# Segment sums of z and z times x as one matmul of 132 columns, with two copies and two stores per segment

## The chip, the cores and the metric

The kernel runs on one core of one Trainium2 chip. The metric is the device time of one execution in microseconds (us), the median of several runs. Engines are named TensorE (PE), VectorE (DVE), ScalarE (ACT), GpSimd (POOL) and SyncE (SP); SP issues DMAs and does no arithmetic.

## The reference, cut to what matters

A graph of 12500 nodes with 64 channels has 412500 edges sorted by destination. Three averaging layers and a layer norm give `x`. Then each edge computes a flux, and the fluxes are summed by destination:

```python
fs = _mlp(x_send, flux_...); fr = _mlp(x_recv, flux_...)
flux_send = einsum('ecd,ed->ec', fs.reshape(n_e, c, 2), nvec)
flux_recv = einsum('ecd,ed->ec', fr.reshape(n_e, c, 2), nvec)
a_ws = _mlp((x_send + x_recv) * 0.5, a_Wh, ...)      # three relu layers, a linear one, a layer norm
flux = 0.5 * (flux_send + flux_recv) - 0.5 * a_ws * (x_send - x_recv)
agg = segment_sum(flux, dst, num_segments=N)
return _layernorm(x + agg)
```

Only `a_ws` needs work for each edge. Its normalised value is z times a factor of the edge; summed over the edges of a destination it enters once alone and once times the sender's x. So the edge pass has to give, for each node, sums of z and of z times x, beside the sums of the flux parts and of the sender's x.

## The kernel before, in words

The program builds an adjacency, runs three averaging layers, computes the per-node parts (`node_rows`), then runs `edge_pass` (line 1356) and `finish` (line 1680). The change lies in `edge_pass`.

`edge_pass` walks 403 steps (HS). A step is a chunk of 1024 edges (HE), held as 8 tiles (TL) of 128 edges, and has two segments, u = 0 and u = 1, of 4 tiles each. The destinations of a segment lie in a window of 32 nodes (NW) that starts at `base_of(s)`. Every engine has its own program and its own order; semaphores tie them together. An engine's program for one step of the loop works on chunks of different age, so the stages overlap:

- GpSimd (line 1469): waits for the edge table `et` of the chunk and for the buffer, then issues 8 indirect gathers, one per tile, of node rows into `rows` (a ring of 8 chunks).
- ScalarE: copies the gathered y (`take_y`), then the relus of three older chunks, then z from PSUM and its squares (`squares`, chunk h-4), then for chunk h-5 the copies of both segments' sums out of PSUM (`take`, line 1590), then the square root for chunk h-4 (`root`).
- VectorE: selection matrices for the new chunk (`spread`, lines 1644 to 1651), which need `et` and `near`; z times x, the sum of squares and the scaled selection for an old chunk (`scale`).
- TensorE: transposes (`turn`), two layers, the last layer, then `sums` for chunk h-4. In `sums`, the PSUM tile of a segment has four strips of 32 partitions, 66 columns (W6) wide: strip 0 takes two flux products per tile, strip 1 the sender's x, strip 2 z, strip 3 z times x. That is 5 matmuls per tile. Then the last segment's sums are carried over: where the new window starts at a node inside the old one, four matmuls with one output row (line 1535) add that node's partial sums. They need the copy of the segment before, so line 1532 waits for it.
- SyncE (line 1439): its queue carries in each step the store of segment u = 0 of the chunk 8 steps back, the load of `et`, of `near`, of two blocks `yd`, and the store of u = 1. Windows overlap, and a later store must overwrite an earlier one, so a store waits (line 1434) until all stores before it have landed; it also waits for the copy (line 1429).

The semaphores that the steps touch are `seg_made` (a segment's matmuls are done), `seg_out` (its copy is done), `stored` (stores landed, 16 for each DMA) and `et_in`. `finish` reads the sums `ACC` with four parts of 66 for each node; it is not changed.

Of the kernel before, what the change touches and what calls it, by code (L numbers as in the profile page):

```python
# [34 lines left out]
ACT = mybir.ActivationFunctionType  # L35
AX = mybir.AxisListType.X

P = 128
N = 12500
# [8 lines left out]
NP = P * J  # L48
# [26 lines left out]
TL = HE // P  # L75
HS = -(-E // HE)
SUB = HE // 2
SUBS = 2 * HS
# [3 lines left out]
NW = 32  # L82
WK = 3 * NW
RB = 8
W6 = C + 2
W5 = 2 * C + 2 * W6
X_Y, X_F0, X_F1 = C, 2 * C, 2 * C + W6
# [1268 lines left out]
def edge_pass(nc, T5, Y3, ET, NEAR16, BASE, BASE_F, ACC, ident, eps_col, aWh, abh, aWo, abo):  # L1356
# [3 lines left out]
    with semaphores(nc) as sem_, ExitStack() as ctx:  # L1360
        sem = lambda name: sem_(f"edge_{name}")
        sb = lambda name, shape, dt=F32: ctx.enter_context(nc.sbuf_tensor(f"edge_{name}", shape, dt))
# [6 lines left out]
        sel = sb("sel", [P, RB, 3, TL, NW])  # L1369
        sel_r = sb("sel_r", [P, 2, TL, NW])  # L1370
        yc = sb("yc", [P, 2, TL, C])
        hT = [sb(f"h{i}", [P, 2, 4 * P]) for i in range(3)]
        z, zx = sb("z", [P, 2, TL, W6]), sb("zx", [P, 2, TL, W6])
        sq = sb("sq", [P, TL, C])
        ssq = sb("ssq", [P, 2, TL])
        seg = sb("seg", [P, RB, W6])
        base_i = sb("base_i", [1, SUBS + 2], I32)
        base_f = sb("base_f", [P, SUBS + 2])
        gap = sb("gap", [P, SUBS])
        edge_of = sb("edge_of", [P, SUBS, 4])  # L1380
        edge_now = sb("edge_now", [P, 2, 2, 4])
        in_quad = sb("in_quad", [P, 4])
        ramp = sb("ramp", [P, NW])
        thirds, part_id = sb("thirds", [P, NW]), sb("part_id", [P, 1])
        node_of = sb("node_of", [P, 1])
# [22 lines left out]
        @block.sync  # L1408
        def _(sp):
            L = sems["loaded"]  # L1410
            sp.dma_start(base_i[:, :], BASE.rearrange("(o s) -> o s", o=1)[:, 0:SUBS + 2]).then_inc(sems["base_in"], 16)
            sp.wait_ge(sems["cleared"], 3)
            for half in range(2):
                r = slice(C * half, C * half + C)
                for i in range(2):
                    sp.dma_start(W[r, i, r], aWh[i + 1, :, :]).then_inc(L, 16)
                for i in range(3):
                    sp.dma_start(bh[r, i:i + 1], abh[i, :].rearrange("(c o) -> c o", o=1)).then_inc(L, 16)
                sp.dma_start(wo[r, :], aWo).then_inc(L, 16)
            sp.dma_start(bo[:, :], abo.partition_broadcast(P)).then_inc(L, 16)  # L1420
            sp.dma_start(base_f[:, :], BASE_F[0:SUBS + 2].partition_broadcast(P)).then_inc(L, 16)
            sp.wait_ge(sems["base_in"], 16)

            def base_of(s):
                return sp.value_load(base_i[0:1, bass.ds(s, 1)], min_val=0, max_val=N - 1)

            def store(h, u):

                sp.wait_ge(sems["seg_out"], 2 * h.c + u + 1)
                sp.sem_inc(sems["storing"], 1)  # L1430
                if u == 0 and early(h, 1):
                    sp.wait_ge(sems["padded"], 16)
                else:
                    sp.wait_ge(sems["stored"], (2 * h.c + u) * 16)
                sp.sem_inc(sems["storing"], 1)
                sp.dma_start(ACC[bass.ds(base_of(2 * h.c + u), NW), :, :].rearrange("n k c -> k n c"),
                             seg[:, h.b % 4 * 2 + u, :]).then_inc(sems["stored"], 16)

            def step(h):
                if not early(h, BACK):  # L1440
                    store(h.back(BACK), 0)
                if not early(h, 4):
                    sp.wait_ge(sems["tp_made"], h.c - 3)
                    sp.sem_inc(sems["storing"], 1)
                sp.dma_start(et[:, h.b, :, :].rearrange("p f t -> p (f t)"),
                             ET[:, h.b % 4, bass.ds(h.turn4 * 4 * TL, 4 * TL)]).then_inc(et_in[h.b], 16)
                sp.dma_start(near[:, h.b % 4, :], NEAR16[bass.ds(h.c * HE, HE)].partition_broadcast(WK)).then_inc(near_in[h.b % 4], 16)
                for u in range(2):
                    sp.dma_start(yd[:, h.b % 4, u, C:2 * C], Y3[bass.ds(base_of(2 * h.c + u) * 3, WK), :]).then_inc(yd_in[h.b % 4], 16)
                if not early(h, BACK):  # L1450
                    store(h.back(BACK), 1)
            chunks(sp, step, HS, RB)
            for c in range(HS - BACK, HS):
                for u in range(2):
                    store(Chunk(0, c, RB), u)
            sp.wait_ge(sems["stored"], 2 * HS * 16)

        @block.gpsimd
        def _(pool):
            small = dict(allow_small_or_imprecise_dtypes=True)  # L1460
            pool.iota(ramp[:, :], pattern=[[1, NW]], base=0, channel_multiplier=0, **small).then_inc(sems["ramps"], 1)
            pool.iota(thirds[:, :], pattern=[[3, NW]], base=3, channel_multiplier=0, **small).then_inc(sems["ramps"], 1)
            pool.iota(part_id[:, :], pattern=[[1, 1]], base=0, channel_multiplier=1, **small).then_inc(sems["ramps"], 1)
            pool.iota(in_quad[:, :], pattern=[[-NW, 4]], base=0, channel_multiplier=1, **small).then_inc(sems["ramps"], 1)
            pool.wait_ge(sems["setup"], 1)
            pool.dma_start(ACC[N:NP, :, :].rearrange("n k c -> n (k c)"),
                           seg[0:NP - N, 0:4, :].rearrange("p s c -> p (s c)")).then_inc(sems["padded"], 16)

            def step(h):
                pool.wait_ge(et_in[h.b], 16 * (h.turn + 1))  # L1470
                if not early(h, RB):
                    pool.wait_ge(sems["seg_made"], 2 * (h.c - RB + 1))
                pool.sem_inc(sems["issued"], 1)
                for t in range(TL):
                    pool.indirect_dma_start(rows[:, h.b, t, :], None, T5,  # L1475
                                            bass.IndirectOffsetOnAxis(ap=et[:, h.b, 0, t:t + 1].bitcast(I32), axis=0))\
                        .then_inc(gathered[h.b], 16)
            chunks(pool, step, HS, RB)

        @block.tensor  # L1480
        def _(pe):
# [35 lines left out]
            def sums(h):  # L1517
                pe.wait_ge(sems["scaled"], h.c + 1)
                for u in range(2):
                    if not early(h, 1):  # L1520
                        pe.wait_ge(sems["seg_out"], 2 * h.c + u - 1)
                    into = lambda q, w=W6: seg_ps[u][q * NW:(q + 1) * NW, 0:w]
                    for k in range(4):
                        t = 4 * u + k
                        row, first = rows[:, h.b, t, :], k == 0
                        pe.matmul(into(0), sel[:, h.b, 1, t, :], row[:, X_F0:X_F0 + W6], start=first, stop=False, tile_position=(0, 0))  # L1526
                        pe.matmul(into(1), sel[:, h.b, 0, t, :], row[:, 0:W6], start=first, stop=False, tile_position=(0, NW))  # L1527
                        pe.matmul(into(2), sel_r[:, h.b % 2, t, :], z[:, h.b % 2, t, :], start=first, stop=False, tile_position=(0, 2 * NW))  # L1528
                        pe.matmul(into(3), sel_r[:, h.b % 2, t, :], zx[:, h.b % 2, t, :], start=first, stop=False, tile_position=(0, 3 * NW))  # L1529
                        pe.matmul(into(0), sel[:, h.b, 2, t, :], row[:, X_F1:X_F1 + W6], start=False, stop=False, tile_position=(0, 0))  # L1530
                    if u or not early(h, 1):
                        pe.wait_ge(sems["seg_out"], 2 * h.c + u)
                    before = seg[:, (h.b * 2 + u - 1) % RB, :]
                    for q in range(4):
                        mm = pe.matmul(seg_ps[u][q * NW:q * NW + 1, 0:W6], edge_now[:, h.b % 2, u, q:q + 1], before, start=False, stop=True,  # L1535
                                       tile_position=(0, q * NW))
                    mm.then_inc(sems["seg_made"], 1)

            def step(h):
# [13 lines left out]
        def _(act):  # L1553
# [31 lines left out]
            def take(h):  # L1585
                for u in range(2):
                    act.wait_ge(sems["seg_made"], 2 * h.c + u + 1)
                    if not early(h, 4):
                        act.wait_ge(sems["stored"], (2 * h.c + u - 7) * 16)
                    act.activation(seg[:, (h.b * 2 + u) % RB, :], seg_ps[u][:, 0:W6], ACT.Copy).then_inc(sems["seg_out"], 1)  # L1590

            def step(h):
                take_y(h)
# [12 lines left out]
        def _(dve):  # L1606
# [12 lines left out]
            o.link(dve.tensor_reduce(node_of[:, :], thirds[:, :], AX, ALU.add))  # L1619
            dve.wait_ge(sems["loaded"], n_loaded)  # L1620
            o.link(dve.tensor_tensor(gap[:, :], base_f[:, 1:SUBS + 1], base_f[:, 0:SUBS], ALU.subtract))
            for q in range(4):
                o.link(dve.tensor_scalar(edge_of[:, 1:SUBS, q], gap[:, 0:SUBS - 1], in_quad[:, q:q + 1], None, ALU.is_equal))
            for t in (wo, bo):
                o.link(dve.tensor_reduce(wmean[:, :], t[:, :], AX, ALU.add))
# [743 lines left out]
```

## Time and profile before

| | us |
|---|---|
| median of 3 runs | 8119.69 |
| lowest, highest | 8109.3, 8120.28 |
| profiled execution, its own time | 8122.33 |
| its span in the trace | 8118.4 |
| PE busy | 6197.5 |
| DVE busy | 3389.5 |
| ACT busy | 3031.5 |
| POOL busy | 3473.1 |

The span is cut into what each engine did; a share of busy time is an average over stages that have different limits. The edge pass runs from about 3776 to 7930 us of the span, and the 218 us behind it hold its last stores and `finish`. The mean granted clock of TensorE over the span is 0.89 of full speed.

### The profile page before, as it was taken

To read this page: it belongs to the slowest core of one execution; us is meant where nothing else is said; L and a number is where in the kernel's file an instruction comes from. 1 tells how busy PE (TensorE), PEld (TensorE's weight loads), DVE (VectorE), ACT (ScalarE), POOL (GpSimd) and SP (SyncE) were. 2 spreads that over 40 slices of the span, in tenths; PEclk is the share of its full clock that TensorE was granted. 3 is DMA by queue.
4 is the path that set the end of the run, shared out by engine and by line. 5 is a ranking of instruction groups with operands and counts; after the bars stand their busy time and mean duration, and the time that the engine had idled before them with its cause. 6 is when DMAs were issued, how large, how long until landed. Compare 5 with 4: busy or idle time off the path is not lost. (4 is left out here: it accounts for less than half of the span.)

```text
span 8118.4 us, 221405 instructions
## 1 busy us (share of the span) xinstructions
PE 6197.5 (76%) x84069; PEld 5210.7 (64%) x84471; DVE 3389.5 (42%) x6011; ACT 3031.5 (37%) x5425; POOL 3473.1 (43%) x3551
## 2 busy tenths in 40 slices
PE   0159999999999999975777777777777777777770
PEld 0149999999999999942555555555555555555550
DVE  5459999992111000054333333333333333333337
ACT  0159999992000000011433444433443434344440
POOL 6720000000000000003777777777777777777760
PEclk9999999999999999976888888888888888888885
DMA  5222222224454545433555555555555555555554
GB/s 114 69 98 125 117 113 113 113 126 174 193 206 192 202 192 206 192 98 91 136 137 137 138 137 137 137 136 136 137 137 137 137 137 137 137 137 137 137 123 148
DMA packets 582284, 1137.03 MB, mean 140 GB/s; under 512 B 364135, under 2 KB 412967, under 8 KB 561108
## 3 DMA queue, kind: packets, MB, share of 16 engines
q1 hardware_dynamic: 413120, 666.18, 24.3%
q0 software_dynamic: 164192, 439.34, 22.2%
q10 hardware_dynamic: 4164, 20.53, 0.8%
q8 instruction: 533, 8.73, 0.4%
q14 instruction: 275, 2.25, 0.1%
HBM read 901.14 MB, written 224.54 MB: 139 GB/s over the span
## 5 line engine op out<-in xcount | busy, mean ns | idle before, releaser
L1475 POOL DMA_INDIRECT edge_rows<-node_table,edge_et x3224 | 3133.1, 972 | 982.5 <-issue 940.1
L933 PE MATMUL two_acc<-x_parts,two_win 128*128 128x192 bf16 x19208 | 1586.9, 247 | 17.1 <-DMA two_win<-adjacency 14.1
L933 PEld LDWEIGHTS two_acc<-x_parts,two_win 128*128 128x128 fp8e4 x19208 | 1586.2, 98 | 17.9 <-issue 17.5
L1219 POOL COPY node_row<-node_x 128x512 f32<-128x512 f32 x13 | 8.0, 616 | 3225.8 <-DVEq L1259 3212.0
L881 ACT ACTIVATE one_win<-one_count 128x784 fp8e4<-128x784 f32 x1568 | 1284.0, 824 | 96.6 <-PE one_count L844 3.9
L1662 DVE TENSOR_TENSOR edge_zx<-edge_zp,edge_rows 128x512 f32<-128x512 f32 x403 | 279.0, 692 | 2127.3 <-ACT edge_z L1574 2061.5
L1503 PE MATMUL edge_mp<-edge_h,edge_W 128*128 128x512 f32 x1612 | 1117.0, 832 | 0.0
L1561 ACT ACTIVATE edge_yc<-edge_rows 128x512 f32<-128x512 f32 x403 | 254.0, 630 | 2188.8 <-DMA edge_rows<-node_table,edge_et 2177.2
L830 PE MATMUL one_acc<-x_parts,one_win 128*128 128x192 bf16 x9604 | 1025.3, 246 | 0.5 <-ACT one_win L881 0.5
L1535 PE MATMUL edge_seg<-edge_seg,edge_edge_now 128*1 128x66 f32 x6448 | 293.3, 229 | 838.9 <-ACT edge_seg L1590 837.7
L844 PE MATMUL one_count<-one_high,one_low 128*128 128x196 bf16 x6272 | 810.6, 251 | 48.7 <-ACT one_win L881 27.0
L830 PEld LDWEIGHTS one_acc<-x_parts,one_win 128*128 128x128 fp8e4 x9604 | 817.5, 97 | 0.8 <-issue 0.7
L1526 PE MATMUL edge_seg<-edge_rows,edge_sel 128*32 128x66 f32 x6448 | 795.7, 222 | 1.3 <-DVE edge_sel_r L1668 1.2
L1530 PE MATMUL edge_seg<-edge_rows,edge_sel 128*32 128x66 f32 x6448 | 787.5, 221 | 0.0
L1528 PE MATMUL edge_seg<-edge_z,edge_sel_r 128*32 128x66 f32 x6448 | 766.7, 233 | 0.0
L1529 PE MATMUL edge_seg<-edge_zx,edge_sel_r 128*32 128x66 f32 x6448 | 766.4, 233 | 0.0
L1527 PE MATMUL edge_seg<-edge_rows,edge_sel 128*32 128x66 f32 x6448 | 766.3, 233 | 0.0
L1492 PE MATMUL edge_tp<-ident,edge_yc 128*128 128x128 f32 x1612 | 536.5, 352 | 282.7 <-issue 198.5
L1535 PEld LDWEIGHTS edge_seg<-edge_seg,edge_edge_now 128*1 128x1 f32 x6448 | 128.8, 81 | 892.6 <-ACT edge_seg L1590 890.7
L819 DVE TENSOR_TENSOR one_high<-one_values,one_slot 128x3136 bf16<-128x3136 bf16 x392 | 699.7, 1785 | 0.0
L946 DVE TENSOR_REDUCE two_xw<-two_acc 128x128 f32<-128x384 f32 x98 | 54.6, 558 | 1410.9 <-PE two_acc L933 1410.9
L1302 ACT ACTIVATE node_stat<-node_stat,eps_col 128x8 f32<-128x8 f32 (+1 forms) x13 | 3.9, 301 | 1667.1 <-DVEq L1256 1667.1
(267 smaller groups left out, 10396.9 us busy)
## 6 DMA issues: line engine op xcount, KB each, us to landing
two_win<-adjacency SPq DMA_DIRECT2D x98, 3136.0 KB, 10.2
adjacency<-one_win SPq DMA_DIRECT2D x49, 3136.0 KB, 9.3
edge_near<-near_ids SPq DMA_DIRECT2D x403, 192.0 KB
edge_rows<-node_table,edge_et POOLq DMA_INDIRECT x3224
node_sums<-edge_seg SPq DMA_DIRECT2D x806, 33.0 KB
end_sums<-node_sums SPq DMA_DIRECT2D x7, 1848.0 KB
edge_yd<-y_parts SPq DMA_DIRECT2D x806, 12.0 KB
end_own<-node_table SPq DMA_DIRECT2D x7, 1820.0 KB
```

The lines of the kernel that those rows point to most:

```text
L819: dve.tensor_tensor(high[:, k % HOTS, :, :, :], ramp(0, 2 * J), ids(1, 2 * J), ALU.is_equal)\
L830: mm = pe.matmul(acc[h.b][:, half * 3 * C:(half + 1) * 3 * C], win[:, h.b, half, j, :].bitcast(FP8), now[:, j, :], start=(j == 0), stop=(j ...
L844: mm = pe.matmul(to, low[:, k, 2 * g + i // 2, :, i % 2], high[:, k, 2 * g + i // 2, :, i % 2], start=True, stop=True)
L881: act.activation(to, count[s % 2][:, :, 0:4 * J].rearrange("p b (n v) -> p v b n", n=2), ACT.Copy, saturate=True).then_inc(taken, 1)
L933: mm = pe.matmul(acc[b][:, half * 3 * C:(half + 1) * 3 * C], win[:, b, half, j, :].bitcast(FP8), now[:, j, :], start=(j == 0), stop=(j == ...
L1475: pool.indirect_dma_start(rows[:, h.b, t, :], None, T5, bass.IndirectOffsetOnAxis(ap=et[:, h.b, 0, t:t + 1].bitcast(I32), axis=0))\
L1503: pe.matmul(mp[i - 1][:, :], W[:, i - 1, :], hT[i - 1][:, h.b % 2, :], start=True, stop=True)\
L1526: pe.matmul(into(0), sel[:, h.b, 1, t, :], row[:, X_F0:X_F0 + W6], start=first, stop=False, tile_position=(0, 0))
L1527: pe.matmul(into(1), sel[:, h.b, 0, t, :], row[:, 0:W6], start=first, stop=False, tile_position=(0, NW))
L1528: pe.matmul(into(2), sel_r[:, h.b % 2, t, :], z[:, h.b % 2, t, :], start=first, stop=False, tile_position=(0, 2 * NW))
L1529: pe.matmul(into(3), sel_r[:, h.b % 2, t, :], zx[:, h.b % 2, t, :], start=first, stop=False, tile_position=(0, 3 * NW))
L1530: pe.matmul(into(0), sel[:, h.b, 2, t, :], row[:, X_F1:X_F1 + W6], start=False, stop=False, tile_position=(0, 0))
```

## The change

The tiles z and zx become one tile `zz`, in which a tile's z and its z times x lie side by side. One matmul of 132 columns sums both into strip 2 of PSUM; strip 3 is gone. So a segment has 4 matmuls per tile in place of 5 and 3 carries in place of 4, one of them 132 wide. Because strips 0 and 1 are 66 wide and strip 2 is 132 wide, the copy out of PSUM becomes two (64 partitions x 66, 32 partitions x 132) and so does the store; every count of `stored` goes by 32 in place of 16. The layout of `ACC` in memory stays.

```diff
-        z, zx = sb("z", [P, 2, TL, W6]), sb("zx", [P, 2, TL, W6])
+        zz = sb("zz", [P, 2, TL, 2, W6])
+        z, zx = zz[:, :, :, 0, :], zz[:, :, :, 1, :]
-        seg = sb("seg", [P, RB, W6])
+        seg = sb("seg", [3 * NW, RB, 2 * W6])
...
-                    sp.wait_ge(sems["stored"], (2 * h.c + u) * 16)
+                    sp.wait_ge(sems["stored"], (2 * h.c + u) * 32)
                 sp.sem_inc(sems["storing"], 1)
-                sp.dma_start(ACC[bass.ds(base_of(2 * h.c + u), NW), :, :].rearrange("n k c -> k n c"),
-                             seg[:, h.b % 4 * 2 + u, :]).then_inc(sems["stored"], 16)
+                to, own = ACC[bass.ds(base_of(2 * h.c + u), NW), :, :], seg[:, h.b % 4 * 2 + u, :]
+                sp.dma_start(to[:, 0:2, :].rearrange("n k c -> k n c"), own[0:2 * NW, 0:W6]).then_inc(sems["stored"], 16)
+                sp.dma_start(to[:, 2:4, :].rearrange("n k c -> n (k c)"), own[2 * NW:3 * NW, :]).then_inc(sems["stored"], 16)
...
-                        pe.matmul(into(2), sel_r[:, h.b % 2, t, :], z[:, h.b % 2, t, :], start=first, stop=False, tile_position=(0, 2 * NW))
-                        pe.matmul(into(3), sel_r[:, h.b % 2, t, :], zx[:, h.b % 2, t, :], start=first, stop=False, tile_position=(0, 3 * NW))
+                        pe.matmul(into(2, 2 * W6), sel_r[:, h.b % 2, t, :], zz[:, h.b % 2, t, :, :].rearrange("p k c -> p (k c)"),
+                                  start=first, stop=False, tile_position=(0, 2 * NW))
...
-                    for q in range(4):
-                        mm = pe.matmul(seg_ps[u][q * NW:q * NW + 1, 0:W6], edge_now[:, h.b % 2, u, q:q + 1], before, start=False, stop=True,
-                                       tile_position=(0, q * NW))
+                    for q in range(3):
+                        w = 2 * W6 if q == 2 else W6
+                        mm = pe.matmul(seg_ps[u][q * NW:q * NW + 1, 0:w], edge_now[0:3 * NW, h.b % 2, u, q:q + 1], before[:, 0:w], start=False,
+                                       stop=True, tile_position=(0, q * NW))
...
-                        act.wait_ge(sems["stored"], (2 * h.c + u - 7) * 16)
-                    act.activation(seg[:, (h.b * 2 + u) % RB, :], seg_ps[u][:, 0:W6], ACT.Copy).then_inc(sems["seg_out"], 1)
+                        act.wait_ge(sems["stored"], (2 * h.c + u - 7) * 32)
+                    own = seg[:, (h.b * 2 + u) % RB, :]
+                    act.activation(own[0:2 * NW, 0:W6], seg_ps[u][0:2 * NW, 0:W6], ACT.Copy)
+                    act.activation(own[2 * NW:3 * NW, :], seg_ps[u][2 * NW:3 * NW, 0:2 * W6], ACT.Copy).then_inc(sems["seg_out"], 1)
```

The tables `edge_of`, `edge_now` and `in_quad`, which say where the carry goes, have 3 entries in place of 4.

## Rows read from the trace of the kernel before

**Rows 1.** The edge pass: window, busy time of each engine, granted clock, DMA share, GB/s.
```profile
core 0: us, PE busy (x) PEld busy (x) DVE busy (x) ACT busy (x) POOL busy (x), PEclk, DMA share, GB/s
3776.00:7930.00 4154.00, 3030.41 (x48361) 2175.03 (x48763) 1446.88 (x3638) 1648.42 (x3627) 3133.67 (x3225) 0.83 0.56 135
```

**Rows 2.** Instruction groups, the page: count, busy us, mean ns, idle before them, releaser.
```profile
L1475 POOL DMA_INDIRECT edge_rows<-node_table,edge_et x3224 | 3133.1, 972 | 982.5 <-issue 940.1
```

**Rows 3.** Line 1475's gathers over the edge pass: ns min/median/max; waits: us, times, longest.
```profile
L1475 POOL DMA_INDIRECT edge_rows<-node_table,edge_et x3224: 946/949/1528, 3779.9 to 7894.2; - x190
...
POOL edge_rows L1475 <- issue: 940.1, 3085, 0.3
POOL edge_rows L1475 <- DMA edge_et<-edges_turned: 33.8, 111, 0.3
```

**Rows 4.** Timeline of SyncE's DMA issues, three steps: start, us, what.
```profile
5270.38 0.66 SPq L1436 DMA_DIRECT2D node_sums<-edge_seg  x1
5271.48 0.37 SPq L1445 DMA_DIRECT2D edge_et<-edges_turned  x1
5272.06 0.34 SPq L1447 DMA_DIRECT2D edge_near<-near_ids  x1
5273.44 1.50 SPq L1449 DMA_DIRECT2D edge_yd<-y_parts  x2
5276.10 0.64 SPq L1436 DMA_DIRECT2D node_sums<-edge_seg  x1
...
5280.66 0.65 SPq L1436 DMA_DIRECT2D node_sums<-edge_seg  x1
...
5290.28 0.62 SPq L1436 DMA_DIRECT2D node_sums<-edge_seg  x1
...
5295.87 4.43 SPq L1436 DMA_DIRECT2D node_sums<-edge_seg  x2
```

**Rows 5.** Release of line 1435's wait (first, last start); SyncE's waits, 3900 to 7800 us.
```profile
L1435 SPq EVENT_SEMAPHORE  x1: 17/17/17, 5279.2 to 5279.2; - x1
...
L1435 SPq EVENT_SEMAPHORE  x1: 17/17/17, 5298.6 to 5298.6; - x1
...
SPq L1430 <- ACT edge_seg L1590: 462.0, 202, 5.7
SPq L1435 <- DMA node_sums<-edge_seg: 316.4, 204, 2.6
```

**Rows 6.** Issue durations of SyncE's DMAs, 5000 to 6000 us: ns min/median/max.
```profile
L1436 SPq DMA_DIRECT2D node_sums<-edge_seg x195: 614/642/668, 5002.6 to 5995.6; - x195
...
L1445 SPq DMA_DIRECT2D edge_et<-edges_turned x98: 150/363/370, 5003.5 to 5996.5; - x98
...
L1449 SPq DMA_DIRECT2D edge_yd<-y_parts x196: 319/323/922, 5005.5 to 5999.6; - x196
```

**Rows 7.** Waits of ScalarE and TensorE, 5000 to 6000 us (98 steps).
```profile
ACT edge_yc L1561 <- DMA edge_rows<-node_table,edge_et: 521.0, 98, 8.3
...
PE edge_seg L1535 <- ACT edge_seg L1590: 210.1, 72, 6.4
```

**Rows 8.** Instruction groups of the edge pass, 3776 to 7930 us.
```profile
L1528 PE MATMUL edge_seg<-edge_z,edge_sel_r 128*32 128x66 f32 x6448 | 766.7, 233 | 0.0
...
L1590 ACT ACTIVATE edge_seg<-edge_seg 128x66 f32<-128x66 f32 x806 | 175.8, 218 | 236.9 <-PE edge_seg L1535 217.5 <-issue 9.8 <-DMA node_sums<-edge_seg 9.5
```

**Rows 9.** Timelines: the 172nd load of the edge table, the first gather of the 172nd step.
```profile
5515.48 0.37 SPq L1445 DMA_DIRECT2D edge_et<-edges_turned  x1
...
5526.58 1.19 POOL L1475 DMA_INDIRECT edge_rows<-node_table,edge_et  x1 [0.30 <-issue]
```

**Rows 10.** The stores after the last gathers, window 7905 to 7945 us.
```profile
L1436 SPq DMA_DIRECT2D node_sums<-edge_seg x11: 602/603/629, 7905.7 to 7941.1; - x11
```

**Rows 11.** Timelines of GpSimd and VectorE from 5513.8 to 5518.8 us.
```profile
5513.87 0.95 POOL L1475 DMA_INDIRECT edge_rows<-node_table,edge_et  x1 [0.30 <-issue]
5515.12 1.10 POOL L1475 DMA_INDIRECT edge_rows<-node_table,edge_et  x1 [0.30 <-issue]
...
5514.99 0.40 DVE L1649 TENSOR_TENSOR edge_sel<-edge_ramp,edge_et 128x256 f32<-128x256 f32 x1
...
5515.77 0.42 DVE L1651 TENSOR_TENSOR edge_sel<-edge_sel,edge_et 128x256 f32<-128x256 f32 x1
```

More of the change, by code:

```diff
@@ L1379, in edge_pass @@
         gap = sb("gap", [P, SUBS])
-        edge_of = sb("edge_of", [P, SUBS, 4])
-        edge_now = sb("edge_now", [P, 2, 2, 4])
-        in_quad = sb("in_quad", [P, 4])
+        edge_of = sb("edge_of", [P, SUBS, 3])
+        edge_now = sb("edge_now", [P, 2, 2, 3])
+        in_quad = sb("in_quad", [P, 3])
         ramp = sb("ramp", [P, NW])
@@ L1455, in _ @@
                     store(Chunk(0, c, RB), u)
-            sp.wait_ge(sems["stored"], 2 * HS * 16)
+            sp.wait_ge(sems["stored"], 2 * HS * 32)
         @block.gpsimd
@@ L1463, in _ @@
             pool.iota(part_id[:, :], pattern=[[1, 1]], base=0, channel_multiplier=1, **small).then_inc(sems["ramps"], 1)
-            pool.iota(in_quad[:, :], pattern=[[-NW, 4]], base=0, channel_multiplier=1, **small).then_inc(sems["ramps"], 1)
+            pool.iota(in_quad[:, :], pattern=[[-NW, 3]], base=0, channel_multiplier=1, **small).then_inc(sems["ramps"], 1)
             pool.wait_ge(sems["setup"], 1)
             pool.dma_start(ACC[N:NP, :, :].rearrange("n k c -> n (k c)"),
-                           seg[0:NP - N, 0:4, :].rearrange("p s c -> p (s c)")).then_inc(sems["padded"], 16)
+                           seg[0:NP - N, 0:2, :].rearrange("p s c -> p (s c)")).then_inc(sems["padded"], 16)
             def step(h):
@@ L1521, in sums @@
                         pe.wait_ge(sems["seg_out"], 2 * h.c + u - 1)
-                    into = lambda q, w=W6: seg_ps[u][q * NW:(q + 1) * NW, 0:w]
+                    into = lambda q, w: seg_ps[u][q * NW:(q + 1) * NW, 0:w]
                     for k in range(4):
@@ L1525, in sums @@
                         row, first = rows[:, h.b, t, :], k == 0
-                        pe.matmul(into(0), sel[:, h.b, 1, t, :], row[:, X_F0:X_F0 + W6], start=first, stop=False, tile_position=(0, 0))
-                        pe.matmul(into(1), sel[:, h.b, 0, t, :], row[:, 0:W6], start=first, stop=False, tile_position=(0, NW))
-                        pe.matmul(into(2), sel_r[:, h.b % 2, t, :], z[:, h.b % 2, t, :], start=first, stop=False, tile_position=(0, 2 * NW))
-                        pe.matmul(into(3), sel_r[:, h.b % 2, t, :], zx[:, h.b % 2, t, :], start=first, stop=False, tile_position=(0, 3 * NW))
-                        pe.matmul(into(0), sel[:, h.b, 2, t, :], row[:, X_F1:X_F1 + W6], start=False, stop=False, tile_position=(0, 0))
+                        pe.matmul(into(0, W6), sel[:, h.b, 1, t, :], row[:, X_F0:X_F0 + W6], start=first, stop=False, tile_position=(0, 0))
+                        pe.matmul(into(1, W6), sel[:, h.b, 0, t, :], row[:, 0:W6], start=first, stop=False, tile_position=(0, NW))
+                        pe.matmul(into(2, 2 * W6), sel_r[:, h.b % 2, t, :], zz[:, h.b % 2, t, :, :].rearrange("p k c -> p (k c)"),
+                                  start=first, stop=False, tile_position=(0, 2 * NW))
+                        pe.matmul(into(0, W6), sel[:, h.b, 2, t, :], row[:, X_F1:X_F1 + W6], start=False, stop=False, tile_position=(0, 0))
                     if u or not early(h, 1):
@@ L1621, in _ @@
             o.link(dve.tensor_tensor(gap[:, :], base_f[:, 1:SUBS + 1], base_f[:, 0:SUBS], ALU.subtract))
-            for q in range(4):
+            for q in range(3):
                 o.link(dve.tensor_scalar(edge_of[:, 1:SUBS, q], gap[:, 0:SUBS - 1], in_quad[:, q:q + 1], None, ALU.is_equal))
```

## The prediction

> **What bounds the kernel now.** I read the stages first: the edge pass fills 4154 of the 8118.4 us, and none of its engines is full; GpSimd is the busiest with 3134 us [rows 1]. Then the costliest group: all of GpSimd's time is 3224 indirect gathers of 972 ns, each after 0.30 us in which the engine waits for nothing but its own issue [rows 2]. The waits of GpSimd confirm it: in the whole pass no gather is held for over 0.3 us, whatever is named as its releaser [rows 3]. So GpSimd issues gathers back to back, eight a step, and a step costs 8 x (972 + 305) ns = 10.21 us; 403 steps are 4116 us. The waits of ScalarE and TensorE show engines behind it: in 98 steps ScalarE waits 521.0 us for gathered rows (5.3 us a step), TensorE 210.1 us for ScalarE's copy (2.1 us a step) [rows 7].
>
> Next I looked for the second bound, since a step that loses work on engines with room cannot get shorter but can get longer. It is SyncE's queue. It carries, in order: the store of a segment (u=1), a wait for the next chunk's segment copy, a wait that the store before has landed, the store (u=0), and the loads of the edge table, the near ids and two blocks of y. Only one store may be in flight. In the stretch shown SyncE is not held by ScalarE but by its own chain: u=0 stores start at 5280.66, 5290.28 and (5295.87 + 4.43 less the 0.62 of that store) 5299.68, which is 9.62 and 9.40, mean 9.51 us a step [rows 4]. Within it, the u=1 store of 5276.10 releases the wait at 5279.2 and that of 5295.87 at 5298.6, so a store takes 3.1 and 2.7, mean 2.9 us from issue to landing [rows 4, 5]. In the average step SyncE does also wait for ScalarE's segment copy, 462.0 us in 382 steps [rows 5]; it is kept at 10.21 by the gathers, through ScalarE. Its margin is 10.21 - 9.51 = 0.70 us a step.
>
> **The change part by part.**
> TensorE: of the 40 sum matmuls of a step 8 go, 8 become 132 columns wide; two of the eight carry matmuls go, two become 132 wide. A 66-column one takes 233 ns [rows 8]; a 132-column one, not in the trace, between 233 and 466. Strip 0 already takes two 66-column matmuls per tile, so strip 2 with one of 132 (by the columns 466) ends with it: I take 0 for the sums. The wide carry adds 0 to 0.23 us twice to the chain carry, copy, carry. ScalarE: two copies more a step, at 218 ns each [rows 8], so up to 0.44 us (0 at the least, where they fit into its waits), and that much later for what is queued behind them there (the square root, then VectorE's scaling). Together 0.9 us at most of the 2.1 us in which TensorE waits and the 5.3 us of ScalarE: hidden, cost 0. Without that cover it would be 0.9 x 403 = 363 us. VectorE and the strided z and zx: same elements, 0. Set-up (a wider clear, one list of edges fewer): under 1 us, 0. DMA: per segment 128 pieces of 264 bytes become 64 of 264 and 32 of 528; the engines are 56% busy [rows 1] and nothing waits for their throughput but the landings below: 0. The clock of 0.83 bounds only TensorE, which has room.
>
> SyncE: this is the path. Each store becomes two DMAs on one queue, and both waits for the landing now ask for both.
> (a) Issue. The present store takes 0.642 us to issue, the plain loads 0.363 and 0.323 [rows 6]. The first half keeps the store's three-level form with two strips in place of four: between 0.36 and 0.64, I take 0.64, its nearest row. The second half is a plain pattern of 32 rows: between 0.32 and 0.64, I take 0.34. Between two issues lie register instructions: 5272.06 - 5271.48 - 0.37 = 0.21 us [rows 4]. So each store costs 0.64 + 0.21 + 0.34 - 0.64 = +0.55 us of SyncE's time, bounds +0.25 and +0.85. For the u=0 store all of this is in the chain.
> (b) Landing. After the u=1 store SyncE has nothing left to do but wait, so there the issue itself is covered and the landing counts. The second half starts 0.85 us after the first; its landing I take as the present store's less the shorter issue, 2.9 - 0.3 = 2.6 us. Both have landed 3.45 us after the start in place of 2.9: +0.55 us. Lower bound 0 (the second is in before the first), upper +0.85 (the second takes the full 2.9 and 0.85 is simply added). For the u=0 store the landing has 5.7 us of other issues beside it (5270.38 to 5276.10) and stays hidden.
> The chain gains 0.55 + 0.55 = 1.10 us a step (bounds 0.25 and 1.70): 9.51 + 1.10 = 10.61 us against GpSimd's 10.21. SyncE becomes the bound by 0.40 us a step, x 403 = +161 us. Queued behind the waits on SyncE are the edge table (GpSimd's addresses and VectorE's selection wait for it), the near ids and y: so it is GpSimd that will wait, for the edge table.
> SyncE's lead is used up first: the 172nd table is issued at 5515.48 and the 172nd step's gathers start at 5526.58 [rows 9]; with 3 us of landing 8 us are in hand, so -8 us.
> The tail: after the last gather 11 stores run 7905.7 to 7941.1, 3.5 us each, one after another [rows 10]; nine of them come after the copies slow down, x 0.55 = +5 us.
> Sum, against the profiled execution's own 8122.33 us (span 8118.4): 8122 + 161 - 8 + 5 = 8280 us. The median of the three runs, 8119.69, is 2.6 us below, which is inside their spread.
>
> The Trainium skill, "DMA: Bandwidth & Descriptors", section "Anatomy of one DMA", puts a DMA's fixed cost at about 2.0 us, most of it the receipt of the write. By that figure, an estimate, the second half would be in at 0.85 + 2.0 = 2.85 us, term (b) would be 0, the chain 9.51 + 0.55 = 10.06 us, under GpSimd's step, and the change would cost nothing but the tail. This case's trace has 3.1 and 2.7 us under the gathers' traffic [rows 4, 5], so I keep 0.55, but it is the strongest argument for the second case below.
>
> **The rivals.**
> Not slower: SyncE stays under GpSimd. The point is an addition of 0.70 us a step, in the middle of my bounds' lower half: an issue of 0.45 for the two-strip half gives (a) 0.36, and with (b) 0.3 the chain is 10.17. For it: fewer pieces, each half smaller. Against it: the issue cost seen follows the form of the pattern, not the bytes [rows 6]. Time: 8122 and a tail of 3 = 8125 us.
> Slower by much: both upper bounds, or a second DMA that queues behind the first: 1.70 us, chain 11.21, 403 x 1.00 - 8 + 8 = +403, 8525 us.
> Faster: gathers are stretched from 0.95 to 1.10 us when VectorE's selection instructions run beside them [rows 11]; the copies move these by 0.4 us. At the most all of the excess goes, (972 - 946) ns x 3224 = 84 us [rows 2, 3]; but the three selection instructions together are as long as one gather's step, so they always meet one; a third of it is -28 us, 8094 us. It needs SyncE under its margin as well.
> That the compiler splits the wide matmul again would show in the counts and moves nothing.
>
> **How the numbers follow.** SyncE the bound near 1.10: 0.60; much slower: 0.10; hidden: 0.24; faster: 0.06. A measurement of this kernel tells 0.2%, 16 us, from no change. So faster 0.06, same 0.24, slower 0.70. The likeliest case gives 8280 us; the range starts below the hidden case, at 8105, and ends at 8440 (an addition of 1.48 us), leaving out about 0.05 below and 0.08 above.
>
> **What would show it.** Right: GpSimd's waits name the edge table with more than 0.3 us a time in nearly every step, some 0.4 us a step; SyncE's wait for ScalarE's copy all but disappears, its wait for the landing stands in every step; two store issues near 0.64 and 0.34. TensorE's share falls. Wrong: GpSimd still without a wait over 0.3 us (then my issue or landing terms are too high), or TensorE's or ScalarE's waits ending at 0 (then their cover was the misjudged part).

## The result and the profile after

The changed kernel takes 8275.81 us (median of 8 runs, 8261.46 to 8288.84), the kernel before 8119.98 in the same runs. The ratio is 1.0194, with a 95% interval of 1.0183 to 1.0205: 1.9% slower. The profiled execution has 8278.55 us of its own and a span of 8276.9.

First the edge pass, and GpSimd in it. These are the window, the group of the gathers and the engine's waits in the changed kernel:

```profile
core 0: us, PE busy (x) PEld busy (x) DVE busy (x) ACT busy (x) POOL busy (x), PEclk, DMA share, GB/s
3776.00:8090.00 4314.00, 3242.70 (x40301) 2232.09 (x40703) 1450.88 (x3644) 1922.67 (x4433) 3180.61 (x3225) 0.82 0.51 128
...
L1477 POOL DMA_INDIRECT edge_rows<-node_table,edge_et x3224 | 3180.0, 986 | 1086.8 <-issue 992.6
...
POOL edge_rows L1477 <- issue: 992.6, 3100, 1.1
POOL edge_rows L1477 <- DMA edge_et<-edges_turned: 87.6, 117, 2.8
```

Against [rows 1 to 3]: the pass grew, nothing else did (3776 us stand ahead of it in both, and behind it 188 us before, where the 218 given above is wrong, and 187 now). The gathers run from 3781.4 to 8046.9 us where they ran from 3779.9 to 7894.2 [rows 3], which is 151 us more. 104 us of it are idle time before gathers (1086.8 against 982.5 [rows 2]), and a gather now waits up to 2.8 us for the edge table, which never held one for more than 0.3 before [rows 3]. The other 47 us are longer gathers, 986 ns against 972. The tail after the last gather is 6 us longer.

Who delays the edge table? The issues on SyncE's queue, start and us, of one step of the changed kernel:

```profile
5518.12 0.62 SPq L1438 DMA_DIRECT2D node_sums<-edge_seg  x1
5518.95 0.36 SPq L1439 DMA_DIRECT2D node_sums<-edge_seg  x1
5519.66 0.38 SPq L1447 DMA_DIRECT2D edge_et<-edges_turned  x1
5520.25 0.33 SPq L1449 DMA_DIRECT2D edge_near<-near_ids  x1
5521.62 1.53 SPq L1451 DMA_DIRECT2D edge_yd<-y_parts  x2
...
5524.31 0.60 SPq L1438 DMA_DIRECT2D node_sums<-edge_seg  x1
5525.12 0.36 SPq L1439 DMA_DIRECT2D node_sums<-edge_seg  x1
...
5528.70 0.63 SPq L1438 DMA_DIRECT2D node_sums<-edge_seg  x1
...
L1436 SPq EVENT_SEMAPHORE  x1: 17/17/17, 5527.3 to 5527.3; - x1
```

From the first DMA of the u=0 store to that of the next step are 5528.70 - 5518.12 = 10.58 us, where a step took 9.62 and 9.40 [rows 4]. From the start of the store to the edge table are now 1.54 us (1.10 in the first step of [rows 4]; the means over all steps are 1.51 and 0.96), and the pair of 5524.31 releases its wait at 5527.3, 3.0 us later. The waits of SyncE, 3900 to 7950 us, and of TensorE, ScalarE and VectorE, 5000 to 6000 us:

```profile
SPq L1436 <- DMA node_sums<-edge_seg: 514.6, 323, 2.3
...
PE edge_seg L1538 <- ACT edge_seg L1595: 222.1, 90, 5.7
...
ACT edge_yc L1564 <- DMA edge_rows<-node_table,edge_et: 481.6, 94, 6.8
...
DVE edge_sel_t L1649 <- DMA edge_near<-near_ids: 262.4, 91, 5.1
```

The first row is the point. SyncE's wait for ScalarE's copy, 462.0 us before [rows 5], is gone, and its only wait is for landings. ScalarE and TensorE have their slack still (481.6 and 222.1 us, against 521.0 and 210.1 [rows 7]). The last row is new: VectorE waits for the near ids, which stand behind the edge table on SyncE. Most of the longer gathers go with it: 166 gathers now run beside the near comparison (L1649) and all three selection instructions at once and take 1337 ns in the mean, where 96 such gathers took 1152 ns before. Against 950 ns each, that alone is some 45 us more.

The new operations themselves, groups over the edge pass of the changed kernel:

```profile
L1530 PE MATMUL edge_seg<-edge_zz,edge_sel_r 128*32 128x132 f32 x6448 | 867.3, 277 | 0.0
...
L1595 ACT ACTIVATE edge_seg<-edge_seg 32x132 f32<-32x132 f32 x806 | 219.3, 272 | 9.5
L1594 ACT ACTIVATE edge_seg<-edge_seg 64x66 f32<-64x66 f32 x806 | 170.9, 212 | 261.8 <-PE edge_seg L1538 228.9 <-DMA node_sums<-edge_seg 28.4 <-issue 4.5
```

The wide matmul takes 277 ns, near the lower of the bounds set for it; two copies take 272 + 212 ns where one took 218 [rows 8].

### The profile page after: what moved, and what is told of

It is laid out like the page before. It is cut to its first block and busy times, and to the rows that moved or that the text cites. A ratio compares the mean times of both kernels' runs of the same rounds, so it can differ in the third digit from the quotient of the medians.

```text
span 8276.9 us, 208508 instructions
## 1 busy us (share of the span) xinstructions
PE 6412.8 (77%) x76009; PEld 5269.7 (64%) x76411; DVE 3390.9 (41%) x6010; ACT 3307.0 (40%) x6231; POOL 3520.0 (43%) x3551
## 5 line engine op out<-in xcount | busy, mean ns | idle before, releaser
L1477 POOL DMA_INDIRECT edge_rows<-node_table,edge_et x3224 | 3180.0, 986 | 1086.8 <-issue 992.6
L1505 PE MATMUL edge_mp<-edge_h,edge_W 128*128 128x512 f32 x1612 | 1201.3, 888 | 0.0
L1538 PE MATMUL edge_seg<-edge_seg,edge_edge_now 96*1 96x66 f32 (+1 forms) x4836 | 387.0, 253 | 969.7 <-ACT edge_seg L1595 949.5
L1530 PE MATMUL edge_seg<-edge_zz,edge_sel_r 128*32 128x132 f32 x6448 | 867.3, 277 | 0.0
L1538 PEld LDWEIGHTS edge_seg<-edge_seg,edge_edge_now 96*1 96x1 f32 x4836 | 121.1, 81 | 1061.5 <-ACT edge_seg L1595 1038.9
L1667 DVE TENSOR_TENSOR edge_zz<-edge_zp,edge_rows 128x512 f32<-128x512 f32 x403 | 278.9, 692 | 1201.4 <-ACT edge_zz L1577 1193.8
L1649 DVE TENSOR_SCALAR edge_sel_t<-edge_near,edge_node_of 96x1024 bf16<-96x1024 bf16 x403 | 204.3, 507 | 1156.3 <-DMA edge_near<-near_ids 1114.3
L1530 PEld LDWEIGHTS edge_seg<-edge_zz,edge_sel_r 128*32 128x32 f32 x6448 | 667.7, 109 | 0.0
L1505 PEld LDWEIGHTS edge_mp<-edge_h,edge_W 128*128 128x128 f32 x1612 | 424.7, 291 | 352.9 <-issue 352.9
## 6 DMA issues: line engine op xcount, KB each, us to landing
two_win<-adjacency SPq DMA_DIRECT2D x98, 3136.0 KB, 10.2
```

What stands on the lines that cost most here:

```text
L1477: pool.indirect_dma_start(rows[:, h.b, t, :], None, T5, bass.IndirectOffsetOnAxis(ap=et[:, h.b, 0, t:t + 1].bitcast(I32), axis=0))\
L1505: pe.matmul(mp[i - 1][:, :], W[:, i - 1, :], hT[i - 1][:, h.b % 2, :], start=True, stop=True)\
L1530: pe.matmul(into(2, 2 * W6), sel_r[:, h.b % 2, t, :], zz[:, h.b % 2, t, :, :].rearrange("p k c -> p (k c)"), start=first, stop=False, tile ...
L1538: mm = pe.matmul(seg_ps[u][q * NW:q * NW + 1, 0:w], edge_now[0:3 * NW, h.b % 2, u, q:q + 1], before[:, 0:w], start=False, stop=True, tile_ ...
```

## The experiments

### The store alone, and all but the store

In the kernel before, only the store is cut in two:

```diff
-                sp.dma_start(ACC[...].rearrange("n k c -> k n c"), seg[:, slot, :]).then_inc(sems["stored"], 16)
+                for k in (0, 2):
+                    sp.dma_start(to[:, k:k + 2, :].rearrange("n k c -> k n c"), own[k * NW:(k + 2) * NW, :]).then_inc(sems["stored"], 16)
```

> The kernel before with one edit: each store is issued as two DMAs of two strips each (64 rows of 66 columns), both on SyncE's queue, and the waits ask for both. Matmuls, copies and selection are as before. If SyncE's queue is the whole cause: each issue 0.62 us, 0.21 between them, so +0.8 us a step for the u=0 store and about +0.5 for the landing, a chain of 9.6 + 1.3 = 10.9 us against GpSimd's 10.21: some 8380 us, in any case not below the changed kernel's 8276. If the wide carries and the two copies (ScalarE and TensorE) are the cause: 8120 us. If both have a part: between.

Measured: 8599.05 us, ratio 1.0590 (1.0573 to 1.0608). The store alone makes the kernel slower, by three times what the change costs. GpSimd's waits there:

```profile
POOL edge_rows L1476 <- issue: 936.6, 2946, 1.1
POOL edge_rows L1476 <- DMA edge_et<-edges_turned: 369.1, 220, 4.2
```

The size was missed: 8380 was expected. Averaged over the trace, the step of SyncE is 11.43 us: the pair's issue adds 0.72 us (0.8 was expected), but in the steps without the loop's branch (see below) both halves have landed 3.75 us after the first one's start, where 3.4 was expected and one store took 2.8. The records of the semaphore fit an explanation: before, a store's landing shows as 4 increments a few ns apart behind the one at issue, here each half's as 2. A store of four strips then runs on 4 DMA engines and a half of two strips on 2. The transfers agree: the 128 pieces of a whole store start within 0.71 us, the 64 pieces of a half need 0.60 (first) and 0.80 us (second) for it. The Trainium skill, "DMA: Bandwidth & Descriptors", section "Why a DMA increments its semaphore by 16 and not by 1", says that a DMA runs on the largest number of engines up to 16 that divides the slowest dimension of both its patterns, and that on this queue they are the lowest-numbered ones. The counts 4 and 2 agree; which engines they were, and so whether the second half stood behind the first on the same two, no record here shows.

The other way round, the changed kernel with one store as before:

```diff
-                sp.dma_start(to[:, 0:2, :].rearrange("n k c -> k n c"), own[0:2 * NW, 0:W6]).then_inc(sems["stored"], 16)
-                sp.dma_start(to[:, 2:4, :].rearrange("n k c -> n (k c)"), own[2 * NW:3 * NW, :]).then_inc(sems["stored"], 16)
+                sp.dma_start(to.rearrange("n k c -> k n c"), own[:, 0:W6]).then_inc(sems["stored"], 16)
```

> The changed kernel, but with one store of four strips, issued as before, in place of the two; strip 3 holds zeros, so the sums of z times x are not stored. The wide matmul, the wide carry and the two copies stay. If SyncE's queue is the whole cause: 8120 us, within 16 us. If the copies and the wide carry cost what their cover was said to hide: 8276 us. If GpSimd's longer gathers (986 ns against 972 in the changed kernel, 47 us in all) come from the copies' shift of VectorE and not from SyncE: 8165 us.

Measured: 8126.37 us, ratio 1.0008 (0.9999 to 1.0018). With wide matmul, wide carry and two copies in place, the loss is gone. SyncE waits for ScalarE again:

```profile
SPq L1431 <- ACT edge_seg L1594: 765.9, 343, 3.8
SPq L1436 <- DMA node_sums<-edge_seg: 73.5, 82, 2.1
```

The copies alone, in the kernel before (`own[0:64]` and `own[64:128]` in two activations):

> The kernel before with each copy of a segment's sums out of PSUM made as two (64 partitions each), with one store as before. If the cover of 5.3 us of ScalarE's waits a step holds: 8120 us, within 16 us. If the loop of copy and carry between ScalarE and TensorE is near its bound: up to 0.44 us a step, 8297 us.

Measured: 8125.77 us, ratio 1.0011 (1.0001 to 1.0021). ScalarE's two more instructions a step are hidden; what is left is at most 0.2%.

### The same DMAs in another order

The changed kernel, with the u=1 store ahead of the y loads:

```diff
-                for u in range(2):
-                    sp.dma_start(yd[...], Y3[...]).then_inc(yd_in[h.b % 4], 16)
                 if not early(h, BACK):
                     store(h.back(BACK), 1)
+                for u in range(2):
+                    sp.dma_start(yd[...], Y3[...]).then_inc(yd_in[h.b % 4], 16)
```

> The changed kernel with the u=1 store issued ahead of the two y loads in place of behind them; everything else as it is, two DMAs a store included. The landing of the u=1 store then has the y loads' 2.7 us beside it. If SyncE's chain of issue and landing is the bound: its chain falls from 10.61 to about 9.3 us, under GpSimd's 10.21, and the time goes back to 8125 us. If ScalarE's and TensorE's part were the bound, or if the DMA queue were simply full of more work: 8276 us, unchanged.

Measured: 8128.83 us, ratio 1.0012 (1.0002 to 1.0021). Not one instruction less, and the whole loss is gone but for some 10 us. The waits of SyncE, 3900 to 7950 us, show the chain shorter than GpSimd's step again, and GpSimd has no wait over 0.3 us:

```profile
SPq L1431 <- ACT edge_seg L1595: 246.8, 202, 4.7
SPq L1436 <- DMA node_sums<-edge_seg: 200.9, 345, 2.5
...
POOL edge_rows L1477 <- DMA edge_et<-edges_turned: 23.8, 78, 0.3
```

So it is not the count of DMAs nor their traffic that costs, but the place of the store in a queue that then has nothing to do beside its landing.

### How large the margin was

The kernel before with SyncE kept busy for longer, with no DMA more (n = 5 and n = 16):

```diff
+                for _ in range(n):
+                    sp.sem_inc(sems["storing"], 1)
                 for u in range(2):
                     sp.dma_start(yd[...], Y3[...]).then_inc(yd_in[h.b % 4], 16)
```

> The kernel before with five semaphore increments that nobody waits for, ahead of the y loads on SyncE in every step; no DMA, copy or matmul differs. At 0.075 us each they make SyncE's chain 0.38 us longer: 9.6 to 10.0 us, still under GpSimd's 10.21. Margin theory: no change, 8120 us within 16. If SyncE's time were on the path already (no margin): 0.38 x 403 = 153 us, 8273 us.

> As before, with sixteen such increments: 1.2 us a step on SyncE and not one DMA more. Margin theory: chain 9.6 + 1.2 = 10.8 us, 0.6 over GpSimd, 403 x 0.6 - 8 = some 235 us, 8355 us. If what costs in the changed kernel is the traffic or the count of DMAs and not SyncE's time: 8120 us.

Measured: 8128.08 us with five (ratio 1.0006, 0.9997 to 1.0016) and 8434.42 with sixteen (1.0379, 1.0361 to 1.0396). The margin exists, and beyond it SyncE's time alone makes the kernel slower. Sixteen cost 312 us where 235 were expected, some 80 us too few. SyncE's issues there show where the missing time lies:

```profile
5532.12 1.51 SPq L1451 DMA_DIRECT2D edge_yd<-y_parts  x2
5534.80 4.30 SPq L1436 DMA_DIRECT2D node_sums<-edge_seg  x2
5539.52 0.22 SPq L1445 DMA_DIRECT2D edge_et<-edges_turned  x1
...
5542.32 1.51 SPq L1451 DMA_DIRECT2D edge_yd<-y_parts  x2
5545.00 7.52 SPq L1436 DMA_DIRECT2D node_sums<-edge_seg  x2
5552.93 0.37 SPq L1445 DMA_DIRECT2D edge_et<-edges_turned  x1
```

The pair of stores takes 4.30 us in one step and 7.52 in the next. The long one is where the loop of eight steps goes round, between its two stores. In the kernel before, the branch (line 117) and the first instruction after it, twelve loops, and then the first loop's next wait, the one for ScalarE's copy (line 1430):

```profile
L117 SPq COMPARE_BRANCH  x12: 53/53/53, 5019.3 to 5919.7; - x12
L117 SPq FUSED_REGOPS  x12: 78/78/78, 5021.9 to 5922.2; - x12
...
L1430 SPq EVENT_SEMAPHORE  x1: 17/17/17, 5022.2 to 5022.2; - x1
```

From 5019.3 to 5021.9 SyncE does nothing: 2.6 us once in eight steps. The landing of the u=1 store runs beside it, so the step does not grow by all of it. The same two instructions in the step of 7.52 us of the kernel with sixteen increments, and SyncE's waits for ScalarE there from 3900 to 7950 us:

```profile
L117 SPq FUSED_REGOPS  x1: 73/73/73, 5548.5 to 5548.5; - x1
...
L1430 SPq EVENT_SEMAPHORE  x1: 17/17/17, 5550.6 to 5550.6; - x1
...
SPq L1430 <- ACT edge_seg L1592: 3.0, 3, 1.5
```

Here another 2.1 us pass behind the branch. This second pause stands in nearly every turn of this kernel's loop (2.2 us in the mean) and in no other trace, where the same stretch is 0.3 us or less in the mean. It is not a wait for ScalarE: the copy that line 1430 asks for was done over 10 us earlier. What it is stays open.

The margin can be had without it. Averaged over the trace with sixteen increments, a step with the branch takes 13.76 us and one without 10.65; the mean is 11.04. Its y-side stretch (edge table to u=1 store) is 5.79 us against 4.70 before, so the increments are 1.09 us. Taken off a step without the branch, that leaves 9.56 us for the kernel before. A step with the branch takes 10.75 us in the trace of the kernel before itself, where SyncE hardly waits for ScalarE (0.1 us). Over eight steps the mean is 9.71 us. The run with five increments sets a ceiling: its step is 10.23 us and its y-side stretch 5.13, so the chain before is at most 10.23 - 0.43 = 9.80 us. The margin is then 0.4 to 0.5 us, not 0.70, and the 0.43 us of five increments fit into it. With 9.71 the sixteen come to (9.71 + 1.09 - 10.21) x 403 - 8 = some 230 us, near the 235 expected; the second pause, 2.2 us in each of 49 turns, is 108 us at most. Together that is some 25 us more than measured.

### The order of the two halves

The changed kernel with its two `dma_start` of a store exchanged:

> The changed kernel with the two halves of each store issued in the other order: the plain one (strip of z and z times x, 0.36 us to issue) first, the two-strip one (0.62 us) second. The issue time of the pair is the same. If the landing of a DMA counts from its own start whatever its form: the second now starts 0.57 us after the first in place of 0.82, and both have landed 0.25 us sooner: 8276 - 100 = some 8180 us. If the two-strip half needs longer to land, since its 64 rows of 264 bytes stand on fewer DMA engines: its landing of 2.8 us from its start comes at 3.4 in place of 3.05 us, +0.3 us a step, 8390 us. If the landing is not on the path: 8276 us.

Measured: 8299.84 us, ratio 1.0226 (1.0210 to 1.0241), 24 us above the changed kernel's 8275.81 and none of the three sums. The records of the landings, in steps without the branch: with the plain half second, both are in 3.05 us after the first start, so 2.2 us after its own; with the two-strip half second 3.1, so 2.6 after its own. What the plain half needs when it goes first is seen here too: all increments but the last two, which come at 2.96 and 3.05 us, are in 1.7 us after its start. So the two-strip half is the slow one, the plain one takes 2.2 us when it stands behind it (in the changed kernel its pieces start last in every such step), and the earlier start of the second half is used up by its longer landing. Both theories had a part, and they nearly cancel.

### A version that is faster than both

GpSimd is the bound, so its gathers are what to shorten. In [rows 11] a gather beside VectorE's selection instructions takes 1.10 us. In the kernel before they are given one operand in PSUM in place of two in SBUF:

```diff
-                o.link(dve.tensor_tensor(sel[:, h.b, 0, :, :], ramp[:, :].unsqueeze(1).broadcast_to([P, TL, NW]), wide(1), ALU.is_equal))
-                dve.tensor_tensor(sel[:, h.b, 1, :, :], sel[:, h.b, 0, :, :], wide(2), ALU.mult)
...
+                steps, hit = ramp_ps[:, 0:NW].unsqueeze(1).broadcast_to([P, TL, NW]), sel_ps[:, :, 0:NW]
+                o.link(dve.tensor_tensor(hit, steps, wide(1), ALU.is_equal))
+                dve.tensor_tensor(sel[:, h.b, 0, :, :], steps, wide(1), ALU.is_equal)
+                dve.tensor_tensor(sel[:, h.b, 1, :, :], hit, wide(2), ALU.mult)
...
```

> The kernel before with VectorE's selection matrices computed from operands of which one lies in PSUM: the ramp is copied there once, the comparison is made twice (into PSUM and into SBUF), and the two products read the PSUM copy. Four instructions in place of three. If gathers are stretched (mean 972 ns against a shortest of 946) because these instructions read two operands from SBUF beside GpSimd: the excess of 26 ns x 3224 = 84 us mostly goes, 8050 to 8070 us. If any work of VectorE beside a gather stretches it: unchanged or up by a third of the excess, 8120 to 8148 us.

Measured: 8062.29 us, ratio 0.9928 (0.9912 to 0.9945). One instruction more on VectorE, and the kernel is 0.7% faster: the gathers' group, and the durations of them all, are

```profile
L1476 POOL DMA_INDIRECT edge_rows<-node_table,edge_et x3224 | 3078.9, 955 | 982.6 <-issue 942.9 <-DMA edge_et<-edges_turned 27.7 <-PE edge_seg L1536 11.9
...
L1476 POOL DMA_INDIRECT edge_rows<-node_table,edge_et x3224: 946/948/1212, 3778.2 to 7838.5; - x190
```

955 ns in place of 972, 54 us of busy time less, and the idle time is the same to 0.1 us. The Trainium skill, "GPSIMD Engine Reference", section "Specifications", names VectorE's instructions in a 2-port perf mode and those with two SBUF inputs as the ones that contend with GpSimd for its SBUF interfaces. For the second kind these numbers agree. The other theory, that any work of VectorE stretches a gather, fails in the same traces: in the kernel before, gathers beside no VectorE work take 950 ns and so do those beside z times x (L1662, one operand in PSUM), while those beside the last selection product (L1651) take 1102 in the mean. With the PSUM operand those beside it (L1657) take 950.

With the store moved as above, on the changed kernel:

> The changed kernel with two edits together: the u=1 store ahead of the y loads, and the selection matrices with one operand in PSUM. SyncE's chain is then near 9.3 us, so GpSimd is the bound again and shorter gathers count: if the two theories hold 8050 to 8070 us, under both kernels. If only the queue's holds: 8129 us. If neither: 8276 us.

Measured: 8078.32 us, ratio 0.9949 (0.9933 to 0.9966). It beats both kernels too, but it is 8 us above the range expected: its gathers are at 960 ns, and it is 16 us behind the same edit on the kernel before.

One more instruction had two SBUF inputs, the scaled selection; its factor now goes through PSUM:

> The kernel before with the selection matrices from one PSUM operand, and now also the scaled selection (line 1668): the reciprocal is written to PSUM and read from there. With the three selection products alone the mean gather is 955 ns and the time 8062 us. If this fourth instruction with two SBUF operands stretches gathers too: up to 9 ns x 3224 = 29 us less, 8035 to 8055 us. If it never runs at the sensitive moment: 8062 us.

Measured: 8054.35 us, ratio 0.9917 (0.9903 to 0.9930), gathers at 952 ns: 2.7% below the changed kernel, and the best version here.

```profile
L1476 POOL DMA_INDIRECT edge_rows<-node_table,edge_et x3224: 946/946/1197, 3775.6 to 7826.4; - x190
```

Gathers of up to 1197 ns are left. All 68 of over 990 ns in this trace run beside the near comparison (L1646), which reads one tensor and a column of scalars, both in SBUF. In what mode it runs no record here shows, and moving its operand was not tried.

> The same with the u=1 store ahead of the y loads on SyncE. With shorter gathers GpSimd's step is 10.05 us, and SyncE's chain with its loop branch some 9.95: if their jitter adds, the shorter chain brings 5 to 15 us more; if GpSimd alone counts, the same time as without it.

Measured: 8060.05 us, ratio 0.9925 (0.9909 to 0.9940), which overlaps the one without the edit. On this side GpSimd alone counts.

## Why the prediction came out as it did

The forecast was 8280 us and the measured median is 8275.81. That agreement is better than its parts.

- That GpSimd bounds the kernel before with back-to-back gathers and that SyncE's queue stands close behind: held. The five and the sixteen increments show the margin and its end.
- TensorE, ScalarE, VectorE and DMA throughput at 0: held within 0.2%, by the run with one store and the run with two copies. Three runs that have the copies are some 7 to 10 us slower than the kernel before, with gathers at 973 to 977 ns against 972. The run with five increments, which has no copies, shows the same (6 us, 975 ns), so this is not shown to be the copies'.
- Issue, +0.55 us a step: held. From the u=0 store to the edge table, averaged over the trace, 1.51 us against 0.96.
- Landing, +0.55 us: the step that failed in its size. In steps without the branch both halves are in after 3.05 us against 2.8, +0.25. The second half, taken at 2.6 us from its own start, needs 2.2. It is the smaller and plain one, and its landing was taken from the larger one's row.
- The chain before, 9.51 us, and with it the margin of 0.70: also wrong. The two steps read were steps without the loop's branch. With its share the chain is 9.7 to 9.8 us and the margin 0.4 to 0.5. In the changed kernel a step with the branch takes 11.85 us and one without 10.43, 10.61 in the mean.
- So the chain after, 10.61 us, is as forecast by luck: 0.2 to 0.3 too little on the chain before stood against as much too much on what is added (0.8 to 0.9 in the mean, not 1.10). For an edit that adds between some 0.5 and 0.7 us a step, the same working would have said "no change" where the margin was already used up.
- The lead of -8 us, the tail of +5 us: the gathers' stretch grew 151 us against 161 - 8 = 153, the tail 6 us.
- Of the signs named for a right forecast, the disappearance of SyncE's wait for ScalarE and the issues near 0.64 and 0.34 came (0.62 and 0.36). That nearly every step would wait for the table did not: the 0.4 us a step stand as 104 us of waits, some of 2 us and many of none, and 47 us of longer gathers. SyncE's time sets the sum of both; a longer gather only eats into what would be a wait. The wait for the landing stands in 323 of some 380 steps. That TensorE's share would fall did not come either: it rose from 3030 of 4154 us to 3243 of 4314, 73 to 75% of the pass, with the wide matmul at 277 ns against 233 and the untouched matmuls of the layers at 888 against 832. Why the latter grew was not looked into; TensorE has room, and it costs nothing here.
- The argument of the fixed 2.0 us for a DMA, put beside the prediction, is closer than it was given credit for, though the Trainium skill, "DMA: Bandwidth & Descriptors", section "Anatomy of one DMA", works the figure out for DMAs issued from GpSimd and these are SyncE's: the plain half lands 2.2 us from its start behind the two-strip one, and within 1.7 us when it goes first. It would not have made the change quite free: 9.71 + 0.55 = 10.26 us is just over GpSimd's 10.21, because the branch had taken part of the margin.
- The rival with a saving on gathers had the right mechanism and the wrong edit: with the copies they were 1 to 5 ns longer, the PSUM operand shortened them by 17 to 20.

## What to carry to other kernels

When one engine is the bound and the others have room, work out the second bound before judging an edit: here a queue that arithmetic rows don't show, with one store in flight at a time, was within 0.5 us of a 10.2 us step. Average such a chain over whole turns of the loop, the branch included, not over two clean steps. A wait for a landing wants other work of the same queue issued ahead of it: moving one store in front of two loads was worth 147 of the 156 us that the whole change had cost. And where a run costs more than its sum, look for what that run alone has before the sum is changed: here a second pause of 2.2 us in each turn of the loop, which would have put the margin at 0.3 us.

## What the runs showed of the hardware

- A loop's branch costs SyncE 2.6 to 2.9 us of idle time, once in eight steps. A landing runs beside it, so the step grows by less: 1.2 us in the kernel before, 1.4 in the changed one.
- A DMA of 128 pieces from four strips takes 0.64 us to issue, one of 64 pieces from two strips 0.62 (0.54 to 0.65 where both halves have this form), a plain one of 32 rows 0.36: the form counts, hardly the number of pieces.
- Halving a store by strips made its landing later (3.75 us from the first start against 2.8, in steps without the branch), with half the landing increments for each half. A plain half of 32 rows, sent first, was in after 1.7 us.
- A VectorE instruction with two SBUF operands lengthens a gather beside it (1102 ns in the mean beside the last selection product, 950 beside z times x, which has one in PSUM). With one operand in PSUM, one instruction more cost less: 54 us over 3224 gathers.
